# Moving the row-wise pair sums: which pairs GpSimd and VectorE sum by rows, how row units are spaced, and when the gathers run

## The diff under test

Pairs 14 and 15 go from VectorE's to GpSimd's row sums, and pairs 12 and 13 become VectorE's. So there are 80 row units and 115 cross and inner units (29 rounds) in the same 195 steps. Row units are now put in at even distances in the finished list (every 3.4 units for ScalarE, every 4.6 for GpSimd, VectorE's at most one a round). The gathers of pairs 9 to 12 are spread over units 16 to 48 (before: 16 to 52), those of pairs 13 to 19 over units 48 to 118 (before: each pair's over the units of an earlier pair).

```diff
 STREAMS = (BY_ACT, BY_POOL, BY_DVE)
-ROW_PAIRS = (tuple(range(8, NP)), tuple(range(16, NP)), (14, 15))
+ROW_PAIRS = (tuple(range(8, NP)), tuple(range(14, NP)), (12, 13))
 KEPT_OF = (0, 1, 1)
 ROW_PROD_SLOTS = (4, 2, 1)
 ROW_W_SLOTS = 2
 ROW_SUMS = 16
 
-ROW_EVERY = (2.15, 1.62)
-POOL_EVERY, DVE_EVERY = 2.1, 4
+ROW_SHIFT = (0, 2, 0)
+ROW_EVERY = (3.4, 4.6, 4)
 
 CHUNK = 8
 W_SLOTS = 4
@@ -71,7 +71,7 @@
 PARTIAL_EVERY = 4
...
 SPACER = 128
 
-EVEN_PAIRS, EVEN_UNITS = (9, 10, 11, 12), (16, 52)
+EVEN_PAIRS, EVEN_UNITS = ((9, 10, 11, 12), (13, 14, 15, 16, 17, 18, 19)), ((16, 48), (48, 118))
 
...
 
-    units = []
+    units, waiting, due, summed = [], [[] for _ in STREAMS], [0] * len(STREAMS), 0
     for n, k in enumerate(COMES):
         by_rows = [m for t in STREAMS if k in ROW_PAIRS[t] for m in KEPT[KEPT_OF[t]]]
         own = [("cross", min(m, k), max(m, k)) for m in sorted(COMES[:n]) if m not in by_rows]
         if k == 6:
             own.insert(2, ("inner", 0))
         elif k > 3 and k % 4 == 3:
-            own.insert(6, ("inner", k // 4))
-        units += own
-
-    start = [units.index(("cross", 0, ROW_PAIRS[t][0])) for t in STREAMS]
-    before_pool = start[BY_POOL] - start[BY_ACT]
-    behind = [[] for _ in units]
-    for t in STREAMS:
-        for i in range(BT * len(ROW_PAIRS[t])):
-            k, bt = ROW_PAIRS[t][i // BT], i % BT
-            if t == BY_ACT:
-                at, least = ROW_EVERY[0] * i, 2 * bt
-                if at > before_pool:
-                    at = before_pool + ROW_EVERY[1] * (i - before_pool / ROW_EVERY[0])
-            elif t == BY_POOL:
-                at, least = 2 + POOL_EVERY * i, bt + 1
-            else:
-
-                at, least = -start[t] % ROUND + DVE_EVERY * i, 0
-            behind[max(start[t] + int(at), units.index(("cross", 0, k)) + least)].append(("rows", k, bt, t))
-    units = [u for unit, more in zip(units, behind) for u in [unit] + more]
+            own.insert(min(6, len(own)), ("inner", k // 4))
+        for t in STREAMS:
+            if k in ROW_PAIRS[t]:
+                if k == ROW_PAIRS[t][0]:
+                    due[t] = len(units) + 1 + ROW_SHIFT[t]
+                waiting[t] += [("rows", k, bt, t) for bt in range(BT)]
+        for unit in own:
+            units.append(unit)
+            summed += 1
+
+
+            for t in STREAMS:
+                if waiting[t] and len(units) >= due[t] and (t != BY_DVE or summed % ROUND == 1):
+                    units.append(waiting[t].pop(0))
+                    due[t] += ROW_EVERY[t]
+    assert not any(waiting)
     return units, {k: units.index(("cross", 0, k)) for k in range(1, NP)}
 
...
-BANK_GROUPS = (P // ROW_SUMS, len(ROW_UNITS) - P // ROW_SUMS - 2, 2)
+BANK_GROUPS = (P // ROW_SUMS, P // ROW_SUMS, len(ROW_UNITS) - 2 * P // ROW_SUMS)
 GROUPS_TO = [sum(BANK_GROUPS[:n + 1]) for n in range(3)]
 ROW_COLUMNS = ROW_SUMS * len(ROW_GROUPS)
 LAST_ROWS = ROW_SUMS * BANK_GROUPS[-1]
-DENSE_ROW = 32
+DENSE_ROW = 64
 Z_TURNS_AT = [LAST_OF_GROUP[ROW_GROUPS[to - 1]] + lag for to, lag in zip(GROUPS_TO, Z_TURN_LAG)] + [STEPS]
...
 def plan_dve_sums():
 
     sums_at = {}
-    for row in ROWED[BY_DVE]:
-        s = next(s for s in range(row, STEPS) if s not in sums_at and round_at(s) is not None)
+    for row, end in zip(ROWED[BY_DVE], ROWED[BY_DVE][1:] + [STEPS]):
+        s = next((s for s in range(row, end) if round_at(s) is not None), end - 1)
...
 
@@ -485,12 +481,10 @@
                     h, bt = divmod(i, BT)
                     f = ORDER[2 * k + h]
                     pace, before = 0, summed
-                    if k in EVEN_PAIRS:
-                        first, stop = EVEN_UNITS
-                        at = 2 * BT * EVEN_PAIRS.index(k) + i
-                        pace = first + at * (stop - first) // (2 * BT * len(EVEN_PAIRS))
-                    elif k > EVEN_PAIRS[-1]:
-                        pace = FIRST[k - 2] + i * (FIRST[k - 1] - FIRST[k - 2]) // (2 * BT)
+                    for pairs, (first, stop) in zip(EVEN_PAIRS, EVEN_UNITS):
+                        if k in pairs:
+                            at = 2 * BT * pairs.index(k) + i
+                            pace = first + at * (stop - first) // (2 * BT * len(pairs))
                     while summed < len(ROWED[BY_POOL]) and ROWED[BY_POOL][summed] + 3 <= pace:
                         sum_rows(ROWED[BY_POOL][summed])
                         summed += 1
```

More of the change, by code:

```diff
@@ L145 @@
 LAST_ROWS = ROW_SUMS * BANK_GROUPS[-1]
-DENSE_ROW = 32
+DENSE_ROW = 64
 Z_TURNS_AT = [LAST_OF_GROUP[ROW_GROUPS[to - 1]] + lag for to, lag in zip(GROUPS_TO, Z_TURN_LAG)] + [STEPS]
-assert STEPS == 195 and BANK_ROUNDS * 3 < ROUNDS <= BANK_ROUNDS * 4 and LAST_ROWS == DENSE_ROW and max(BANK_GROUPS) * ROW_SUMS <= P
+assert STEPS == 195 and BANK_ROUNDS * 3 < ROUNDS <= BANK_ROUNDS * 4 and max(BANK_GROUPS) * ROW_SUMS <= P
 INNER_AT = {u[1]: s for s, u in enumerate(UNITS) if u[0] == "inner"}
```

## The computation

```python
e = jnp.stack([tbl_0[ids[:, 0]], ..., tbl_39[ids[:, 39]]], axis=1)      # (512, 40, 64)
i_idx, j_idx = np.triu_indices(40, k=1)
viW = jnp.einsum('bpd,pde->bpe', e[:, i_idx, :], L0_rec_W)              # W: (780, 64, 64)
z = jnp.einsum('bpe,bpe->bp', viW, e[:, j_idx, :])                      # (512, 780)
h = jnp.concatenate([z, dense_ctx], axis=1)                             # (512, 796)
h = jnp.maximum(h @ W_top1 + b_top1, 0.0)                               # 512 wide
h = jnp.maximum(h @ W_top2 + b_top2, 0.0)                               # 256 wide
y = h @ W_top3
```

## The kernel as it stood

| what | value |
|---|---|
| median of 3 runs | 347.69 us (347.64 to 348.21) |
| the profiled execution's own time | 346.31 us |
| its span | 344.1 us |
| TensorE (PE) busy | 331.1 us, 96% |
| VectorE (DVE) busy | 262.0 us, 76% |
| ScalarE (ACT) busy | 221.3 us, 64% |
| GpSimd (POOL) busy | 203.6 us, 59% |
| share of TensorE in the chain that ended last | 89% |

### One profiled run, no edit

The page is one execution under the profiler, slowest core; times in us unless marked ns, Lnnn a source line. Parts: engine busy times, 40 slices in busy tenths (PEclk is TensorE's granted clock), DMA queues, the critical chain, the costliest instruction groups (busy, mean ns, idle before and its releaser), DMA issues.

```text
span 344.1 us, 5846 instructions
## 1 busy us (share of the span) xinstructions
PE 331.1 (96%) x1606; PEld 113.7 (33%) x1606; DVE 262.0 (76%) x247; ACT 221.3 (64%) x1595; POOL 203.6 (59%) x343
## 2 busy tenths in 40 slices
PE   7999999949999899999999999999999999999997
PEld 6333333313332233332333333233233333323332
DVE  3973966556688698988778798999998998989230
ACT  1010300300099999999996899797796779999532
POOL 2788888884677665655465444778887334484000
PEclk9999999978999999999999999999999999999999
DMA  6941231312022133535041030302202010000000
GB/s 220 397 170 20 70 97 24 88 23 78 19 83 88 43 82 109 202 140 171 14 140 46 11 108 13 99 15 72 72 11 66 0 32 1 0 3 0 0 3 0
DMA packets 12754, 24.36 MB, mean 71 GB/s; under 512 B 4001, under 2 KB 4001, under 8 KB 12594
## 3 DMA queue, kind: packets, MB, share of 16 engines
q1 hardware_dynamic: 7954, 19.70, 16.9%
q0 software_dynamic: 4096, 4.20, 5.7%
q10 hardware_dynamic: 672, 0.09, 0.2%
HBM read 23.98 MB, written 0.00 MB: 70 GB/s over the span
## 4 chain that ended last, share of the span: by engine, by line
PE 89%; DMA 3%; issue 3%; POOL 2%; DVE 1%; ACT 0%; ACTq 0%; DVEq 0%
PE y_ps L732 33%; PE y_ps L721 21%; PE z_ps L756 17%; PE t_ps L699 4%; PE y_ps L773 3%; PE t_ps L680 2%; POOL kept L504 2%; PE y_ps L808 2%; PE t_ps L661 2%; PE z_ps L661 2%; DMA kept<-in_tbl,ids_sb 2%; DMA ids_sb<-in_ids 2%; PE y_ps L738 1%; DVE prod L629 1%; PE t_ps L814 1%
## 5 line engine op out<-in xcount | busy, mean ns | idle before, releaser
L548 ACT ACTIVATE row_prod<-row_prod 128x64 f32<-128x64 f32 x768 | 184.2, 252 | 19.1 <-DVE row_prod L615 18.9
L629 DVE TENSOR_TENSOR prod<-y_ps,x 128x1024 f32<-128x1024 f32 x118 | 141.0, 1217 | 39.1 <-PE y_ps L732 24.5
L548 ACT ACTIVATION_READ_ACCUMULATOR row_prod<-row_prod 128x1 f32 x768 | 152.2, 198 | 0.0
L732 PE MATMUL y_ps<-x,w_sb 64*128 64x512 f32 x472 | 124.2, 622 | 8.0 <-issue 5.6
L615 DVE TENSOR_TENSOR row_prod<-y_ps,kept 128x1024 f32<-128x1024 f32 x72 | 87.1, 1218 | 13.9 <-PE y_ps L721 12.0
L504 POOL DMA_INDIRECT rows<-in_tbl,ids_sb x64 | 61.0, 953 | 53.5 <-PE y_ps L732 25.9
L504 POOL DMA_INDIRECT kept<-in_tbl,ids_sb x64 | 62.8, 981 | 28.7 <-issue 11.2
L721 PE MATMUL y_ps<-w_rows_sb,x 64*128 64x512 f32 x288 | 77.0, 618 | 0.2
L732 PEld LDWEIGHTS y_ps<-x,w_sb 64*128 64x128 f32 x472 | 40.4, 187 | 78.5 <-issue 46.9
L471 POOL TENSOR_TENSOR row_prod<-row_prod 128x512 f32<-128x512 f32 (+4 forms) x80 | 48.6, 607 | 29.3 <-DVE row_prod L615 24.1
L756 PE MATMUL z_ps<-prod,selector 128*32 128x512 f32 x492 | 61.4, 613 | 0.0
(11 more groups left out here) (48 smaller groups left out, 111.6 us busy)
## 6 DMA issues: line engine op xcount, KB each, us to landing
w_sb<-in_w_units SPq DMA_DIRECT2D x16, 512.0 KB
w_rows_sb<-in_w_rows SPq DMA_DIRECT2D x18, 256.0 KB
x<-in_ids_one_hot SPq DMA_DIRECT2D x8, 256.0 KB, 4.3
table<-in_small_tables SPq DMA_DIRECT2D x8, 256.0 KB
w_sb<-in_w SPq DMA_DIRECT2D x1, 1792.0 KB
kept<-in_tbl,ids_sb POOLq DMA_INDIRECT x64
rows<-in_tbl,ids_sb POOLq DMA_INDIRECT x64
w_sb<-in_w SPq DMA_DIRECT2D x1, 512.0 KB
```

The costliest lines, as they stand in the source:

```text
L548: ins = act.activation(own, own, ACT.Copy, accum_out=z_rows[:, bt, column:column + 1])
L629: dve.tensor_tensor(prod[:, at:at + 2, :], y_ps[:, s % Y_SLOTS], leaf, ALU.mult).then_inc(prod_ready, 1)
L732: ins = pe.matmul(y_ps[:, slot, h, :], w_sb[own, c % W_SLOTS, at:at + P], x[own, m, :], start=True, stop=True)
```

## A guess before measuring

TensorE, 96% busy with 89% of the chain, was taken to bound the kernel. 347.7 - 3.8 (saved rounds) + 6.5 (new waits from GpSimd's lag) = 350.4 us, range 343.3 to 355 us.

## Measured

Change in run time: +2.4%.

The changed kernel takes 355.57 us (median of 10 runs, 353.12 to 356.85), the kernel before 347.23 us beside it (median of 10): a ratio of 1.0242, 95% interval 1.0206 to 1.0278. The change makes the kernel 2.4% slower. The profiled execution took 355.23 us with a span of 353.1 us, 9.0 us more than before.

What follows compares the result with a forecast made beforehand.

Steps and rivals of the forecast that it cites:

- two saved rounds of selector sums: On TensorE: eight cross units become row units, removing two rounds, 4.0 us less and 0.1 back, about 3.8 us off.
- GpSimd's lag: Units 85 to 119: seven sums and 22 gathers, about 56 us, against 47 to 50; 6 to 9 us behind.
- the direct wait: Units 100 to 125: 5 to 8 us of new waits, VectorE on GpSimd and TensorE on VectorE.
- The counter-case: Same stretch: units take 1.6 us, GpSimd keeps pace, saved rounds come through whole, 344 us; faster by over 0.2%: 0.38.

## Afterwards

### Why the direction was right and the size too small

The prediction said 350.4 us (343.3 to 355.0) from 347.7: 3.8 us off for two saved rounds of selector sums, 6.5 us on for GpSimd's lag, nothing for the rest of the change. Measured were 355.57 us beside 347.23, 2.4% slower and 0.6 us above the top of the range. A unit is here one item of the kernel's fixed list of 195 products, numbered from 0.

**The main cause of the loss is GpSimd, given more work than the stretch holds.** Its gathers of pairs 16 to 19 and its new row sums of pairs 14 and 15 lie in one fixed order between units 81 and 118, and VectorE can't write a third row product before GpSimd has summed the first. In the changed kernel VectorE waited 8.7 us for GpSimd's last add and TensorE 7.5 us for VectorE (6.8 + 0.7 us in two groups). With the gathers of those four pairs stretched to unit 160, and nothing else moved, the kernel took 344.99 us where the changed one, measured once more, took 353.37 us, each beside a kernel before of 343.6 us: 8.4 us. With four of five halvings left out of each GpSimd sum and the gathers left packed it took 344.21 us. Two different ways of relieving GpSimd take away the same loss. The Trainium skill, "GPSIMD Engine Reference", section "4. When to use GPSIMD", says that a DMA issued through GpSimd has its descriptors made by that engine's own cores; the trace agrees in that a gather is busy time on GpSimd, 0.95 us for each 128 rows, which it can't spend on sums.

**Right: the place and size of the direct wait.** The prediction counted seven sums and 22 gathers, 56 us of GpSimd's work, between units 85 and 119, against 47 to 50 us that TensorE needs for these 34 units, so a lag of 6 to 9 us. In the trace those sums and gathers take 55.8 us (177.3 to 233.2 us); with the gathers stretched, VectorE went from product 85 to product 119 in 47.6 us; and product 118, which stands behind the longest wait, starts 8.1 us later in the changed kernel than in the stretched one (224.14 against 216.07 us). It gave 5 to 8 us of new waits; TensorE waited 7.5 us, and 6.3 us in the second measurement of the changed kernel. So the direction was right for the reason given.

**Missed: the clock behind the wait.** The sum had no term for it. After 4.8 us without work TensorE's mean granted clock was 0.80 and 0.78 over the next 16 us, and two groups of eight matmuls took 3.79 and 3.17 us in place of 1.99 us: 3.0 us more. In the second measurement the mean fell to 0.62 over 8 us. The trace of the kernel before had the same signature, unread: after a hole of 5.42 us at 68 us, sixteen selector matmuls took 3.57 us that took 1.85 us ahead of it. From its chain that ended last (start us, us, what):

```profile
63.59 1.85 PE z_ps L756 x16
...
68.22 5.42 issue
...
75.72 3.57 PE z_ps L756 x16
```

The Trainium skill, "TensorE: Matmul & The Clock Gate", section "Part 1: The HAM clock gate (the "warmup" mystery)", puts it that "the default state is throttled, and activity releases the throttle"; the trace agrees, with 1.00 before the hole, 0.80 behind it and 1.00 again later. With this term the lag cost 8.4 us against the kernel with stretched gathers and 9.2 us against the one with short sums, where the prediction had 6.5.

**Missed: 3.8 us of credit, with everything else in the change taken as free.** This is the larger error, and it has two parts. First, the saving was mis-sized. Two kernels with the new gathers and spacing and no lag differ in it: with pairs 14 and 15 taken back from GpSimd, so 31 rounds, it took 346.62 us (4 runs), and with 29 rounds and the short sums 344.21 us. That is 2.4 us saved, not 3.8; with the stretched gathers it is 1.6 us. Second, a term stood at nothing that was not nothing: the same kernel with 31 rounds and no lag took 3.0 us more than the kernel before (346.62 against 343.60 us, a ratio of 1.0103, 1.0051 to 1.0155), and of the change it has only the new gather schedule, the even spacing and VectorE's earlier rows. So with the saved rounds and without the lag the changed kernel ends 0.6 to 1.4 us above the kernel before instead of 3.8 us under it.

The gather schedule is the likely payer. Put alone into the kernel before, it gave a ratio of 1.0176 (1.0111 to 1.0241; 348.8 us from only 4 runs), and the tighter window of pairs 9 to 12 alone 1.0054 (1.0024 to 1.0084). But no kernel with the new row units and the old gather windows was run, 3.0 and some 5 us from four runs each are not one number, and the traces don't name the mechanism: that part of the cause stays open.

**The sum, as measured.** On two chips where the kernel before took 343.6 us: 3.0 us on for the rest of the change, 2.4 us off for the saved rounds and 9.2 us on for the lag give 9.8 us, to the measured 353.37 us. (These are differences of the same medians, so they must add up; how they share the loss rests on kernels with 4 and 10 runs.) Of the lag, the traces show 6.3 us as idle time of TensorE and 2.9 us as longer busy time at a lower mean clock (0.93 against 1.00), between products 100 and 130. Beside the change itself the loss was 8.3 us by the medians. The prediction had 6.5 - 3.8 = 2.7 us.

**The counter-case fell.** It supposed units of 1.6 us in the stretch, at which GpSimd keeps pace; with the gathers stretched they took 47.6/34 = 1.4 us.

### What to carry to other kernels

When an engine has a fixed order of two kinds of work, add both up stretch by stretch against the time that the bounding engine needs for the same stretch; a mean of 59% over the span says nothing about 56 us of work in a slot of 48. A lag on a helper with few buffers goes nearly whole to the bounding engine: here VectorE waited 8.7 us, TensorE 7.5 us, and 4.8 us of that in one piece cost 3.0 us more through the clock. Work that is taken off the bounding engine is a credit only as long as the schedule that comes with it is free: measure that schedule without the work moved, as here it cost 3.0 us against a saving of 2.4 us.

### What was not expected of the hardware

In the kernels here VectorE has one or two waits between 60 and 90 us that are not explained; the profile names "remote" or "another core or an unknown queue" as what ended them. They were 5.99 us at 72 us in the kernel before, 4.84 us at 85 us with the gathers stretched, 1.67 us at 69 us in the changed kernel, and 4.44 us at 77 us in its second measurement. The last two are one and the same kernel, so place and length change with no edit at all. The granted clock of TensorE is lower behind the long ones (0.64 from 74 to 82 us in the kernel before). The chain of the kernel with stretched gathers names it so, in order of time (start us, us, what):

```profile
79.22 1.22 DVE prod L623
80.43 4.75 another core or an unknown queue
85.18 0.03 issue
85.21 0.02 DVEq L622
```

In single traces a shift of some us between two orders of the same work can come from this wait alone, so a difference of half a per cent between such kernels should not be explained by what was changed without a trace of several runs.
